# Turning both tiles of an 8-core recurrent-layer kernel on TensorE instead of by DMA, with a rebuilt beginning

**Profile.** How to read it: one execution, slowest core, us unless ns; L and a number is a source line. 1 busy time by engine, 2 the same in 40 slices (tenths; PEclk the granted TensorE clock), 3 DMA queues, 4 the chain that set the end, 5 groups by cost and what they waited for, 6 DMA issues and landing times.

```text
span 295.0 us, 6525 instructions; the slowest of 8 cores (293.5 to 295.0 us)
## 1 busy us (share of the span) xinstructions
PE 261.7 (89%) x1715; PEld 136.8 (46%) x1715; DVE 262.7 (89%) x629; ACT 267.5 (91%) x327; POOL 147.6 (50%) x175
## 2 busy tenths in 40 slices
PE   0246758999999999999999999999999999999990
PEld 0135637444455444455444555444455544555430
DVE  1688988999999999999999999999999998886655
ACT  1689697799999999999999999999999999999993
POOL 8620001355555555655555555666666666533330
PEclk9999997999999999999999999999999999999996
DMA  6999985178989999899988987979899555553053
GB/s 148 275 251 216 260 244 193 37 146 213 217 161 267 179 222 246 159 232 168 244 202 191 224 203 212 215 169 234 197 223 231 139 133 134 136 173 99 23 179 142
DMA packets 73239, 55.60 MB, mean 189 GB/s; under 512 B 62579, under 2 KB 62835, under 8 KB 73204
## 3 DMA queue, kind: packets, MB, share of 16 engines
q1 hardware_dynamic: 70468, 47.79, 68.5%
q0 software_dynamic: 2736, 7.41, 10.2%
HBM read 25.37 MB, written 16.78 MB: 143 GB/s over the span
## 4 chain that ended last, share of the span: by engine, by line
PE 78%; DMA 7%; ACT 5%; DVE 3%; issue 3%; POOL 2%; DVEq 0%; ACTq 0%; POOLq 0%
PE psO L254 35%; PE psZ L239 34%; DMA W1c<-w 7%; PE psH L277 5%; PE psZ L267 2%; PE psZ L229 1%; ACT eo L433 1%; POOL W1c L771 1%; ACT lo L437 1%; POOL p L774 1%; ACT ez L423 1%; ACT sg L443 1%; DVE tlt L680 1%; ACT xqb L419 1%; PE psO L284 1%
## 5 line engine op out<-in xcount | busy, mean ns | idle before, releaser
L254 PE MATMUL psO<-ternT,xqT 128*128 128x512 bf16 x512 | 120.5, 379 | 0.6 <-DMA xqT<-xqb 0.6
L239 PE MATMUL psZ<-W1c,xnT 128*128 128x512 bf16 x496 | 112.1, 379 | 0.0
L846 POOL TENSOR_TENSOR p<-xb,p 128x1024 f32<-128x1024 f32 x30 | 70.7, 2357 | 12.9 <-DVE p L635 12.7
L254 PEld LDWEIGHTS psO<-ternT,xqT 128*128 128x128 bf16 x512 | 47.6, 97 | 54.0 <-issue 1.0
L239 PEld LDWEIGHTS psZ<-W1c,xnT 128*128 128x128 f16 x496 | 47.3, 98 | 51.7
L818 POOL TENSOR_SCALAR xn<-xb,rs,nm 128x1024 f16<-128x1024 f32 x28 | 33.5, 1195 | 54.8 <-DVE wq L581 54.7
L547 DVE BATCH_NORM_STATS2 st<-xb 128x6 f32<-128x512 f32 x64 | 40.8, 679 | 5.3 <-DMA xb<-x 5.3
L591 DVE TENSOR_REDUCE mx<-psH 128x1 f32<-128x1024 f32 x32 | 39.2, 1224 | 4.1 <-PE psH L277 4.1
L635 DVE SCALAR_TENSOR_TENSOR p<-psO,ncc,qd 128x1024 f32<-128x1024 f32 x31 | 39.6, 1279 | 0.7 <-DVE qd L628 0.7
L410 ACT ACTIVATE xqm<-psH,c,ninv 128x1024 bf16<-128x1024 f32 x32 | 38.3, 1198 | 0.0
L443 ACT ACTIVATE sg<-lo 128x1024 f16<-128x1024 f32 x31 | 32.8, 1057 | 5.0 <-ACT lo L437 0.8
(11 more groups left out here) (83 smaller groups left out, 289.1 us busy)
## 6 DMA issues: line engine op xcount, KB each, us to landing
out<-p SPq DMA_DIRECT2D x31, 512.0 KB, 4.6
xb<-x SPq DMA_DIRECT2D x30, 512.0 KB, 4.8
W1c<-w POOLq DMA_DIRECT2D x8, 256.0 KB, 20.0
p<-wf POOLq DMA_DIRECT2D x4, 512.0 KB, 14.4
xb<-x POOLq DMA_DIRECT2D x2, 512.0 KB, 10.7
wfx<-wf POOLq DMA_DIRECT2D x2, 512.0 KB, 27.2
eo<-wf POOLq DMA_DIRECT2D x1, 512.0 KB, 20.0
lo<-wf POOLq DMA_DIRECT2D x1, 512.0 KB, 26.1
```

The source lines that it names most:

```text
L239: last = pe.matmul(psZ[:, h * 512:(h + 1) * 512], xnT[t % NXT][:, ic * 128:(ic + 1) * 128], W1c[ic][:, h * 512:(h + 1) * 512], start=(ic = ...
L254: last = pe.matmul(o[:, h * 512:(h + 1) * 512], xqT[t % NQT][:, ic * 128:(ic + 1) * 128], ternT[:, ic * DM + h * 512:ic * DM + (h + 1) * 512],
L846: g.tensor_tensor(p[t % NP][:], xb[t % NX][:], p[t % NP][:], ALU.subtract).then_inc(gD, 1)
```

**Old kernel.**

- measured time, median of 3: 297.15 us (296.51 to 297.27)
- the profiled execution's own time: 296.53 us
- span of the profile, slowest core: 295.0 us
- busy: TensorE / VectorE / ScalarE / GpSimd: 261.7 (89%) / 262.7 (89%) / 267.5 (91%) / 147.6 us (50%)
- ScalarE, mean of one: round_q (L410), shift (L419), gate_out (L443): 1198, 1053, 1057 ns
- evictions or passes of 128x512 in the last tile: ScalarE L453, L455; VectorE L653: 0.69, 0.63; 0.69 us
- z1 matmuls (L239), o3 matmuls (L254), xh matmuls (L277), busy: 112.1, 120.5, 19.9 us
- chain that ended last, by engine: PE 78%, DMA 7%, ACT 5%, DVE 3%, issue 3%
- last two weight blocks (wfx): issued by 11.3 us, landing 27.2 us after issue (median)
- DMA, mean rate: 189 GB/s; 62,579 of 73,239 packets under 512 B

**Task.**

```python
# per row of x (1024 features); xn = layernorm(x)
B = xn @ W2 + b2;  C = xn @ W3 + b3          # 16 columns each
delta = softplus(xn @ W1 + b1)               # 1024 x 1024
s = xn * delta * sum(B * C)
xh = xn @ H                                  # Hadamard, 1024 x 1024, scaled
scale = max(abs(xh)) / 7                     # per row
xq = clip(round(xh / scale), -8, 7) * scale
wq = ternary(weight)                         # per output row: -scale, 0, +scale
out = x + s * silu(xq @ wq.T)
```

**Patch.** Every tile is turned on TensorE. turn_x(c+3) goes ahead of z1(c) and writes the psO buffer that o3(c-1) takes later in the same iteration; ScalarE copies its first 512 columns, VectorE the other 512. turn_q(c+1) goes between the two halves of o3(c-1), into psH, the buffer that xh also uses; it reads the rounded tile with its offset, and the copy out of PSUM (evac_q) takes the offset away, so the separate shift pass is gone. On ScalarE round_q moves from behind exp_z of the same iteration to between gate_log and gate_out, for a tile one later. In the beginning row 0 of W1 and of W2, W3 comes by a broadcasting DMA, four small scale operations go to GpSimd, the loads have another order, and z1 of tile 0 runs in four parts as its chunks arrive. The main parts:

```diff
             def z1(t, h):
                 if h == 0:
                     wait_xnt(pe, t)
+                    pe.wait_ge(aEZ, t)
...
                     if t == 0:
                         pe.wait_ge(aTE, KC)
-                        pe.wait_ge(aXT, TX)
-                    wait_xqt(pe, t)
+
+                    pe.wait_ge(aXT, min(nt, t + TX + (t > 0)))
+                    if t > 0:
+                        pe.wait_ge(vXT, min(nt, t + TX + 1) - TX)
+                    pe.wait_ge(aQT, max(TQ, t + 1))
...
             def xh(t):
                 pe.wait_ge(vW, t + 1)
-                if t >= 1:
+
+                if t > TQ:
+                    pe.wait_ge(aQT, t)
+                elif t >= 1:
                     pe.wait_ge(aRD, t)
...
             def turn_x(t, b):
-                pe.wait_ge(aXN, t + 1)
+                if t < XA:
+                    pe.wait_ge(aXN, t + 1)
+                else:
+                    pe.wait_ge(gXN, t - XA + 1)
                 for ic in range(KC):
                     sl = slice(ic * 128, (ic + 1) * 128)
                     last = pe.matmul(psO[b][:, sl], xn[t % NXN][:, sl], Hs[:, 128:256], start=True, stop=True)
                 last.then_inc(pX, 1)
 
-            def turn_q(t, b):
-                pe.wait_ge(aSH, t + 1)
+            def turn_q(t, ps):
+                pe.wait_ge(aRD, t + 1)
                 for ic in range(KC):
                     sl = slice(ic * 128, (ic + 1) * 128)
-                    last = pe.matmul(psO[b][:, sl], xqb[t % 2][:, sl], Hs[:, 128:256], start=True, stop=True)
+                    last = pe.matmul(ps[:, sl], xqm[t % 2][:, sl], Hs[:, 128:256], start=True, stop=True)
                 last.then_inc(pQ, 1)
-
-            def spread_w23():
...
             pe.wait_ge(sHS, 16)
             turn_x(0, 0)
-            spread_w1()
-            spread_w23()
+            turn_x(1, 1)
             xh(0)
-            bcm(0)
-            turn_x(1, 1)
             pe.wait_ge(aXT, 1)
             turn_x(2, 0)
+            bcm(0)
             pe.wait_ge(aXT, 2)
-            turn(0, 1)
+            turn_q(0, psO[1])
             pe.wait_ge(aXT, 3)
-            turn(1, 0)
+            turn(0, 0)
+            xh(1)
+            pe.wait_ge(aQT, 1)
+            turn(1, 1)
+            z1_first(0)
+            z1_first(1)
             pe.wait_ge(aTE, 1)
-            turn_q(0, 1)
+            turn_q(1, psO[0])
+            xh(2)
+            z1_first(2)
             pe.wait_ge(aTE, 2)
-            turn(2, 0)
-            pe.wait_ge(aQT, 1)
+            turn(2, 1)
+            pe.wait_ge(aQT, 2)
+            turn_x(3, 0)
+            pe.wait_ge(aTE, 3)
             turn(3, 1)
-            xh(1)
-            z1_first()
-            pe.wait_ge(aTE, 3)
-            turn_x(3, 0)
-            pe.wait_ge(aTE, 4)
-            turn_q(1, 1)
-            xh(2)
             pe.wait_ge(aXT, 4)
             turn(4, 0)
+            z1_first(3)
+            pe.wait_ge(aTE, 4)
+            turn(5, 1)
             bcm(1)
-            pe.wait_ge(aQT, 2)
-            turn(5, 1)
+            z1(1, 0)
+            z1(1, 1)
             pe.wait_ge(aTE, 5)
             turn(6, 0)
             pe.wait_ge(aTE, 6)
             turn(7, 1)
-            z1(1, 0)
-            z1(1, 1)
 
             for c in range(C0, nt + LAG):
                 if C0 < c < LT - 1:
+                    if c + 3 < nt:
+
+                        if c == 2:
+                            pe.wait_ge(aXT, TX + 1)
+                            pe.wait_ge(vXT, 1)
+                        if c >= 3:
+                            pe.wait_ge(vP, c - 2)
+                        turn_x(c + 3, (c - 1) % 2)
                     z1(c, 0)
                     z1(c, 1)
                 o3(c - LAG, 0)
+                if c + 1 < nt:
+                    turn_q(c + 1, psH)
                 if c + 1 < LT:
                     bcm(c + 1)
                 elif c == LT:
                     bcm(LT)
                 o3(c - LAG, 1)
+                if c == C0:
+                    turn_x(TX, 1)
                 if c + F < nt:
                     xh(c + F)
...
                 ac.wait_ge(pX, t + 1)
-                ac.activation(xnT[t % NXT][:], psO[b][:], AF.Copy).then_inc(aXT, 1)
-
-            def evac_q(t, b):
+                if t >= NXT:
+                    ac.wait_ge(pZ, t - NXT + 1)
+                n = DM if t < TX else 512
+                ac.activation(xnT[t % NXT][:, 0:n], psO[b][:, 0:n], AF.Copy).then_inc(aXT, 1)
+
+            def evac_q(t, ps):
                 ac.wait_ge(pQ, t + 1)
-                ac.activation(xqT[t % NQT][:], psO[b][:], AF.Copy).then_inc(aQT, 1)
-
-            def evac_w1r():
-                ac.wait_ge(pR1, 1)
-                ac.activation(w1r[:], psZ[:], AF.Copy).then_inc(aR1, 1)
+                if t >= NQT:
+                    ac.wait_ge(pO, 2 * (t - NQT) + 2)
+                ac.activation(xqT[t % NQT][:], ps[:], AF.Copy, scale=-1.0, bias=160.0).then_inc(aQT, 1)
 
             def round_q(t):
                 ac.wait_ge(vNI, t + 1)
                 if t >= 2:
-                    ac.wait_ge(aSH, t - 1)
+                    ac.wait_ge(pQ, t - 1)
                 ac.activation(xqm[t % 2][:], psH[:], AF.Identity, scale=ninv[t % 2][:],
                               bias=c160[:]).then_inc(aRD, 1)
-
-            def shift(t):
-                ac.wait_ge(aRD, t + 1)
-                if TQ <= t - 2:
-                    wait_xqt(ac, t - 2)
-                elif t >= 2:
-                    ac.wait_ge(pQ, t - 1)
-                ac.activation(xqb[t % 2][:], xqm[t % 2][:], AF.Copy, scale=-1.0, bias=160.0).then_inc(aSH, 1)
 
...
             for c in range(C0, nt + LAG):
                 if LT - 1 <= c < nt:
+                    if c + 1 < nt:
+                        evac_q(c + 1, psH)
                     gate(c - LAG)
                 if c < nt:
                     exp_z(c)
-                if c + F - 1 < nt:
-                    round_q(c + F - 1)
+                if c == C0:
+                    round_q(TQ)
                 if c < nt:
                     softplus(c)
-                if c + F - 1 < nt:
-                    shift(c + F - 1)
+                if c < LT - 1:
+                    evac_q(c + 1, psH)
                 if c + F + 3 < nt:
                     log_var(c + F + 3)
                 if c < LT - 1:
                     gate_exp(c - LAG)
                 if c + F + 3 < nt:
                     inv_std(c + F + 3)
+                if c == C0:
+                    evac_x(TX, 1)
+                if c + 4 < nt:
+                    evac_x(c + 4, c % 2)
                 if c < LT - 1:
                     gate_log(c - LAG)
+                if c + F < nt:
+                    round_q(c + F)
                 if c < LT - 1:
                     gate_out(c - LAG)
...
+            def evac_x2(t, b):
+                dv.wait_ge(pX, t + 1)
+                if t >= NXT:
+                    dv.wait_ge(pZ, t - NXT + 1)
+                dv.tensor_copy(xnT[t % NXT][:, 512:DM], psO[b][:, 512:DM]).then_inc(vXT, 1)
...
+                if c == C0 + 1:
+                    evac_x2(TX, 1)
                 if c + F - 1 < nt:
                     row_max(c + F - 1)
...
                 if c + F - 1 < nt:
                     neg_inverse(c + F - 1)
+                if C0 < c and c + 3 < nt:
+                    evac_x2(c + 3, (c - 1) % 2)
                 if 0 <= c - 1 < LT - 1:
                     times_delta(c - 1)
                 if c + F < nt:
...
+            def scales(a, b):
+                g.wait_ge(aAB, b)
+                g.tensor_scalar(swh[:, a:b], absum[:, a:b], 0.5 / DM, 0.5e-5, ALU.mult, ALU.max)
+                g.tensor_scalar(sw[:, a:b], absum[:, a:b], 1.0 / DM, 1e-5, ALU.mult, ALU.max)
+                g.tensor_scalar(nswh[:, a:b], absum[:, a:b], -0.5 / DM, -0.5e-5, ALU.mult, ALU.min)
+                g.tensor_scalar(nsw[:, a:b], absum[:, a:b], -1.0 / DM, -1e-5, ALU.mult, ALU.min).then_inc(gSW, 1)
...
+            load_xs(2)
+            g.dma_start(out=w1r[:], in_=w1_hbm[0:1, :].broadcast_to([128, DM])).then_inc(sR1, 16)
+            load_w1(0)
+            load_w1(1)
+            load_wf(0)
+            g.dma_start(out=w23r[:], in_=w23_hbm[0:1, 0:32].broadcast_to([128, 32])).then_inc(sR23, 16)
+            g.dma_start(out=W23s[:], in_=w23_hbm[:]).then_inc(sW23, 16)
+            load_wf(1)
+            load_xs(3)
+            load_w1(2)
+            load_w1(3)
+            load_wf(2)
+            load_wf(3)
+            load_w1(4)
+            load_w1(5)
+            load_wf(4)
+            load_wf(5)
+            load_w1(6)
+            load_w1(7)
+            load_wf(6)
+            load_wf(7)
+            bias_z()
             feature0_one(0)
+            feature0_one(1)
+            bias_bc()
+            scales(0, 2)
             dot_scale(0)
-            feature0_one(1)
+            scales(2, 4)
+            feature0_one(2)
+            scales(4, 6)
+            dot_scale(1)
```

(201 more changed lines are left out.)

**Predicted.** TensorE bounds the loop before; after, a VectorE-ScalarE loop of 8.6 us, just above TensorE's 8.45, sets the period. 297.15 + 29 (loop) - 4 (beginning) - 1 (end) = 321 us, range 313 to 331.

**Outcome.** Run time went up by 12.8%.

The changed kernel takes 335.41 us (median), against 297.11 us before; the ratio is 1.128, 95% interval 1.1244 to 1.1316, so it is slower by 38 us. The forecast was slower too, 321 us in a range of 313 to 331; the time lies above the range.

What follows compares the result with a forecast made beforehand.

Steps and rivals of the forecast that it cites:

- TensorE's added work: In the loop, two groups of eight 128-column matmuls per tile, 0.45 us each, make the period at least 8.45 us.
- a ring of waits between VectorE and ScalarE: In the loop, round_q ahead of gate_out ties a one-tile loop of 8.6 us, expected to set the period.
- Forecast for the loop: Over about 28 periods, growth from 7.55 to 8.6 us per period adds 29 us.
- the beginning, forecast as 4 us gained: Before the first full period, less TensorE and ScalarE work and better interleaving gain 4 us, though weights still end late.
- The end, forecast as 1 us gained: At the end, the last tile's DMA turn goes away; counted as 1 us gained in the sum.
- the wait that the forecast put at 0.7 us: At the end, TensorE's idleness for the last tile's DMA turn, 0.7 us, goes away.
- The strongest way to the other side: Beginning's weight turning and first matmuls hidden under loads, loop period grows only 0.3 us: 293 us; chance of faster 0.03.

**Why the direction and the loop were right and the time was wrong.**

The forecast was 321 us; the kernel went from 297.11 to 335.41 us.

**The main cause of the 38 us is TensorE's added work in a loop where it had no gap.** Before, TensorE was busy 7.55 of the 7.55 us of a period. Eight matmuls of 128 columns take 0.45 us, and each tile now needs two such groups more: 8.45 us. With only this work added to the kernel before, and no turn, copy or wait, the kernel took 322.67 us instead of 297.12. The period was 8.45 us there. The DMA turns that went away had been running beside TensorE and had cost it nothing in the loop.

**The second part of the loop's loss was forecast too: a ring of waits between VectorE and ScalarE.** The rounding pass stands ahead of gate_out on ScalarE, so gate product, row maximum, reciprocal, rounding and gate_out follow each other around one tile. The forecast gave 8.6 us for it; the trace shows 8.66. With the two ScalarE passes exchanged the period fell to 8.45 us and the loop to tile 29 became 4.7 us shorter; the kernel took 333.08 us, as the end lost 2.5 us more. Forecast for the loop were 29 us, measured 28.6. The two count differently: the forecast took 28 periods from tile 1's z1 (50.40 us before), the measured 28.6 are 27 periods from tile 2's (57.96 us before), since in the changed kernel tile 1's z1 stands ahead of the last weight turns. About 1 us of the forecast's 29 belongs to the beginning in the measured division.

**The step that failed is the beginning, forecast as 4 us gained: it lost 6.7 us.** The forecast counted the work that the rebuilt order removes from TensorE and ScalarE. It did not follow who waits for whom in the new order. With the new beginning and the old loop the kernel took 301.68 us, 4.6 us more than before, so the rebuilt beginning is a loss by itself. The remainder of the 6.7 us is mostly in the loop's first iteration, which has three short groups more (1.35 us) and a wait of 1.25 us for a copy out of PSUM. The rows of the changed kernel that show it (timeline; then busy time, with the granted clock as the column before the DMA share):

```profile
16.53 0.69 DVE L650 TENSOR_TENSOR W1c<-W1c,w1r 128x1024 bf16<-128x1024 bf16 x1 [5.29 <-DMA W1c<-w]
...
56.09 3.48 PE L236 MATMUL psO<-ternT,xqT 128*128 128x512 bf16 x8 [1.48 <-ACT ternT L450]
...
64.08 0.61 PE L280 MATMUL psO<-Hs,xn 128*128 128x128 f16 x8 [1.25 <-ACT xnT L387]
```

```profile
57.00:58.00 1.00, 1.00 (x4) 0.34 (x3) 1.00 (x3) 1.00 (x1) 0.81 (x2) 0.50 0.00 0
```

Four things were found, not all of them in these rows:

- VectorE waited 5.29 us for the first chunk of W1, ahead of a butterfly whose input was copied out by 13.1 us. Put behind the butterfly, this wait gave back 1.4 us in the loop's start (64.3 to 62.9 us, mean of the cores), and no gain in the time that the measurement could tell.
- The last weight block landed later: near 43.0 us, against 38.8 before, where its abs pass ran at 40.66 us. With that pass and its scales put earlier as well, the loop's first z1 stayed at 62.9 us. The block was there only near 45.1 us in that run, and VectorE took another tile's statistics ahead of the last two blocks.
- z1 of tile 1 moved ahead of the last two weight turns. Before, it covered the wait for the last copy; now TensorE stands idle for that copy (1.48 us) and the first o3 starts at 56.2 us instead of 52.9 (mean of the cores).
- On five of the eight cores that o3 then runs partly at half clock (granted 0.50, the level of 1.2 GHz): eight matmuls in 3.3 us instead of 1.73.

With the old loop behind the new beginning, the four cores that kept the full clock had spans 2.7 us longer than before (mean), and the four with the lower clock another 2.6 us, of which the slower matmuls are about 1.6. How the rest divides over the later loads, the order on VectorE and the uncovered wait stays open.

**The end, forecast as 1 us gained, lost 3.0 us.** The last DMA turn did go, and with it the wait that the forecast put at 0.7 us (0.56 us of idle time in the profile). Little came of it: from the last z1 to the end it takes 15.0 us instead of 15.2 (mean of the cores). The loss lies between z1 of tile 29 and that of tile 30, 13.9 us instead of 11.0. Of it 0.9 us is the work of two short groups, the turns of the last two rounded tiles. For the rest, in the iteration of tile 29's o3 there is no z1 ahead of the turn of the last rounded tile, so the rounding is not ready and TensorE waits; ScalarE starts that rounding only at 307.49 us:

```profile
305.32 1.89 PE L236 MATMUL psO<-ternT,xqT 128*128 128x512 bf16 x8
...
307.49 1.20 ACT L399 ACTIVATE xqm<-psH,c,ninv 128x1024 bf16<-128x1024 f32 x1 [0.28 <-DVE ninv L590]
...
308.84 0.61 PE L287 MATMUL psH<-Hs,xqm 128*128 128x128 f16 x8 [1.63 <-ACT xqm L399]
```

With this one turn moved behind z1 of tile 30 the stretch shrank from 13.9 to 11.7 us, and the kernel took 334.43 us. The forecast had looked only at the wait that goes, not at what takes its place.

The sum of the three: 28.6 against 29, 6.7 against -4, and 3.0 against -1. The beginning and the end missed by 14.7 us together, which is the distance from 321 to the measured 335.4 us within 0.4 us. The strongest way to the other side (short matmuls slipping in for 0.3 us a period, 293 us) is refuted by the 8.45 us period with only matmuls added.

The Trainium skill, page "VectorE: DVE Perf Modes", section "Rules for kernel authors", advises TensorE for a 128x128 transpose if PSUM as destination is fine, and the DMA's crossbar otherwise. Here the measurement decides the other way: on TensorE a tile of eight such blocks cost 0.45 us of a full engine, while the DMA turn of a tile, 4.8 us to landing, cost the loop nothing.

**What to carry to other kernels.**

On an engine with no idle time in the loop, every added instruction is paid in full each period, however short it is; a slow transfer beside it that nobody waits for is free. When a pass moves in the order of one engine, look for the ring of waits that it closes with another engine and add it up: here it was 8.66 us against 8.45 of the busiest engine. A rebuilt beginning or end is not to be priced by the work it removes: follow which long group covered which wait in the old order and see whether it still does, because 10 of 38 us were lost there (a part of them, some 2.3 us, is again the added short matmuls).

**What the runs showed of the hardware that was not expected.**

A gap on TensorE can cost more than its length. In the changed kernel waits of 0.83, 1.11 and 1.48 us stood close together ahead of the first o3, and its matmuls then ran at a granted clock of 0.50 and took 1.6 us longer. With gate_out put ahead of the rounding, 2.63 us of idle time at the end were followed by the same, 1.6 us more. It does not follow every gap: three of eight cores kept the full clock in the first case, and behind the 1.63 us of idle time at the end of the changed kernel the clock stayed at 1.00.

A GpSimd operation held VectorE up in the beginning. The timeline of the changed kernel:

```profile
17.14 0.42 DVE L554 TENSOR_TENSOR uv<-xnT 128x512 f16<-128x512 f16 x1
17.43 1.03 POOL L767 CAST W1c<-b1f 1x1024 bf16<-1x1024 f32 x1 [4.51 <-DVE W1c L650]
17.47 1.27 DVE L556 TENSOR_TENSOR uv<-xnT 128x512 f16<-128x512 f16 x1
```

Two VectorE operations of the same size took 0.42 and 1.27 us; the second began 0.04 us after a GpSimd cast of 1.03 us and ended 0.28 us after it. All eight cores show the same. The Trainium skill, page "SBUF — State Buffer", section "Who interferes with whom", says that a VectorE instruction with two SBUF inputs contends with a GpSimd instruction that reads SBUF. These rows agree: 1.27 us beside the cast, 0.42 alone.
